# Finer sharing of a kernel's last groups, a copied column one step later, one mode copied instead of computed, and five filler matmuls

## The chip, the cores and the metric

The kernel runs on the 8 cores of one Trainium2 chip. Each core takes 2 of the 16 images and works without the others; there is no communication. The metric is the device time in microseconds of the slowest core, as a median over runs. Engines are named as in the profile: PE (TensorE), DVE (VectorE), ACT (ScalarE), POOL (GpSimd), SP (SyncE, which here only issues DMAs).

## The reference

The input is x, float32, of shape (16, 64, 128, 128). Two layers follow one another.

```python
# layer 0: Hartley transform, 20x20 low modes mixed over channels, transform back, blur, mask on columns
x_ht = fft2(x).real - fft2(flip(x)).imag
out_ht[:, :, :20, :20] = compl_mul2d(x_ht[:, :, :20, :20], w1)       # channels 64 -> 64
y = dht_2d(out_ht) / (H * W)
y = gaussian_smoothing_4d(y)                                        # 9 taps along images, channels, rows, columns
y = y * (abs(fftfreq(W)) <= 0.25)
# layer 1: a residual block
out = prelu(bn(conv3x3(bn(y), w1)), a1)
out = prelu(bn(conv3x3(out, w2)) + y, a2)
```

Only 20 x 20 modes come out of the first transform, and about half the columns of y (33 to 95) are zero after the mask, so the output there is one value per channel away from the edges.

## The kernel before, in words

**Transform.** While x streams in from HBM (32 blocks of 1.25 MB through a ring of five buffers), ACT and DVE split each block into a high and a low part and PE multiplies with the tables of the blur along images and of the transform along rows. What is left is turned (`turn_rows`) and transformed along the other axis by the matmuls of L1013, two for each of 21 indices e = 0 to 20 into two PSUM banks: the ten outer indices (0 to 4 and 16 to 20, `OUTER_MODES`) first, the eleven inner ones behind them. Index 20 uses the same data and the same table values as index 0, since tables and `tbuf` are taken modulo 20. A float32 matmul shows as two records in the trace, so the 42 matmuls are 84 records.

**Mixing.** ACT copies the outer indices to `hbuf` (L501, L502; semaphore `modes_out`), POOL and DVE form sums of mirrored entries (`sums_of_mirrored`, L298 and L299), and PE mixes the channels (L1030, 100 matmuls, 200 records). The sums for the inner indices follow in the same way and are needed only by the fifth of ten parts of the mixing.

**Back to columns.** `smooth_channels` (L1054) and `inverse_w` (L1078) make `u`, a table of column functions of the image. ACT writes its first part and a rounded copy (`u_evac_last`, L552 and L556), DVE the remainder (`u_rest`, L831), and then PE starts the first convolution (`conv1`, L1112). PE waits for that remainder in `conv1(0, ...)`, with `wait_ge(w_split, 2)` ahead of it.

**Groups.** From there each of the 2 images passes in 9 groups of 8 columns, 18 groups in all, numbered n = 9b + g, so the last is n = 17. In each step g PE runs `conv2` of group g and lifts, turns and splits later groups. `conv2(n)` is written in two parts: part 0 makes the middle products (12 matmuls, in two halves t = 0 and t = 1; the half t = 1 waits for `v_lo` of the group behind, or, in the last group of an image, for a kept copy of the first one, semaphore `wrapped`), part 1 the outer products and the residual (L1187), after which `conv_full` counts up. Behind them, for each n:

- ACT copies the middle products to `m12` (L626);
- POOL forms their sum and difference in `pq` (L392, L393, 256 elements each), for which the sum of group n - 1 must have been read (`y2_ready`); between these POOL writes the constant middle columns of the output (`fill`, L461);
- DVE adds `pq` and PSUM to `y2` (`sum2`, L875) and applies the last PReLU (`final_sum`, L885, `y3_ready`);
- the result, 128 partitions (2 column parities of 64 channels) by 4 column pairs by 128 rows, is scattered to the output buffer `obuf` in four pieces, one for each (row half, parity). ACT writes three (L602) and DVE one (L891); in the very last group each writes two. This happens in the step behind the group.

Each engine's queue is written out by hand. In step n DVE does: `lo` of group n + 2 (L857), the piece of group n - 1, `sum2(n)`, `final_sum(n)`. ACT does: `m12(n)`, then its pieces of group n - 1. Ahead of `lo` in step n = 15 (g = G - 3) DVE copies the kept column into place (L953, L954) and releases `wrapped`.

**Stores.** Output buffers of image 0 are stored while image 1 is computed. Image 1 (4 MB) is stored when the last group's pieces are done, four DMAs of 512 KB by SP and four by ACT.

Of the kernel before, what the change touches and what calls it, by code (L numbers as in the profile page):

```python
# [5 lines left out]
ACT = mybir.ActivationFunctionType  # L6
ALU = mybir.AluOpType
# [5 lines left out]
CORES, IMAGES, C, N, K = 8, 16, 64, 128, 20  # L13
B = IMAGES // CORES
R = 4
BI = B + 2 * R
KE = K + 1
# [26 lines left out]
WIDE = 128  # L44
# [4 lines left out]
MIX_ORDER = [i for k in range(KH // 2) for i in (k, KH - 1 - k)]  # L49
PCUT = (4, KH - 4)  # L50
OUTER = PCUT[0] + 1
OUTER_MODES = [e for e in range(KE) if e < OUTER or e >= KE - OUTER]
INNER_MODES = list(range(OUTER, KE - OUTER))


# [10 lines left out]
MODES_BANK = (5, 6)  # L66
# [9 lines left out]
G = 9  # L76
# [9 lines left out]
A_BANK, B_BANK, Z1_BANK, TURN_BANK = (0, 1, 2), 3, 4, 5  # L86
# [20 lines left out]

SCATTERED_BY_ACT, SCATTERED_BY_DVE = ((0, 0), (0, 1), (1, 0)), ((1, 1),)
SCATTERED_LAST_BY_ACT, SCATTERED_LAST_BY_DVE = ((0, 0), (0, 1)), ((1, 0), (1, 1))

SPARE_BANK = 7
BUSY_ROWS, BUSY_TURNED = 3, 3

# [5 lines left out]
def conv_seq_kernel(nc, x, wmix, wconv, pcol, prow, fwd, f2tab, cblur, ytab, lift, rowfun, ident, out):  # L123
    with ExitStack() as ctx:
# [6 lines left out]
        bank = ctx.enter_context(nc.psum_tensor("bank", [128, 8, 512], F32))  # L131
# [3 lines left out]
        ident_sb = sb("ident_sb", [128, 128])  # L135
# [23 lines left out]
        hbuf = sb("hbuf", [128, KE, KE], stack=first)  # L159
# [27 lines left out]
        pq = sb("pq", [128, 4, 2, N // 2])  # L187
        y2 = sb("y2", [128, 2, 512])
        y3 = sb("y3", [128, 2, 512])
# [69 lines left out]
        pq_ready = sem("pq_ready")  # L259
        conv_full = sem("conv_full")  # L260
        y2_ready = sem("y2_ready")
# [44 lines left out]
        def column_pieces(n, pieces):  # L306

            b, g = n // G, n % G
            e = 4 * g + 1
            for e0, ne in [(e, 4)] if g != 4 else [(e, 1), (e + 2, 2)]:  # L310
                w0 = 2 * e0 + 92 if e0 < EPAD else 2 * (e0 - EPAD - 1)
                q = (e0 - e) * N
                for half, par in pieces:
                    src = y3[par * C:(par + 1) * C, n % 2, q:q + ne * N].rearrange(
                        "p (e h) -> p e h", e=ne)[:, :, half * 64:half * 64 + 64]
                    dst = obuf[half * C:(half + 1) * C, b, :, w0 + par:w0 + par + 2 * ne - 1:2]
                    yield dst.rearrange("p h e -> p e h"), src, SIGN2[par * C:(par + 1) * C]
# [157 lines left out]
        def _(act):  # L475
# [10 lines left out]
            for n in range(NX):  # L486
# [12 lines left out]

            act.wait_ge(modes_full, 1)  # L500
            act.activation(hbuf[:, 0:OUTER, :], bank[:, MODES_BANK[0], 0:OUTER * KE].rearrange("p (i j) -> p i j", j=KE), ACT.Copy)  # L501
            act.activation(hbuf[:, KE - OUTER:KE, :], bank[:, MODES_BANK[0], OUTER * KE:2 * OUTER * KE].rearrange(  # L502
                "p (i j) -> p i j", j=KE), ACT.Copy).then_inc(modes_out, 1)
            act.wait_ge(modes_full, 2)
            act.activation(hbuf[:, OUTER:KE - OUTER, :], bank[:, MODES_BANK[1], 0:(KE - 2 * OUTER) * KE].rearrange(
# [92 lines left out]
            def columns(n):  # L598

                act.wait_ge(y3_ready, n + 1)  # L600
                for dst, src, sign in column_pieces(n, SCATTERED_LAST_BY_ACT if n == B * G - 1 else SCATTERED_BY_ACT):
                    last = act.activation(dst, src, ACT.Copy, scale=sign)  # L602
                last.then_inc(cols_out[0], 1)

# [77 lines left out]
        def _(dve):  # L682
# [196 lines left out]
            def final_sum(b, g):  # L879
# [4 lines left out]
                        dve.wait_ge(written, n - 1)  # L884
                dve.scalar_tensor_tensor(y3[:, n % 2], y2[:, n % 2], A2, y2[:, n % 2], ALU.mult, ALU.max).then_inc(y3_ready, 1)  # L885

            def columns(b, g):

                dve.wait_ge(y3_ready, G * b + g + 1)
                for dst, src, sign in column_pieces(G * b + g, SCATTERED_LAST_BY_DVE if G * b + g == B * G - 1 else SCATTERED_BY_DVE):  # L890
                    last = dve.tensor_scalar(dst, src, sign, None, ALU.mult)  # L891
                last.then_inc(cols_out[1], 1)

            def step(b, g, more):

                if 0 <= g + LO < more:
                    lo(b, g + LO)
                if g in (0, G):
                    yt_evac(b + g // G, TURN_Y_AT[0])
                elif g in TURN_Y_AT and more > G:  # L900
                    yt_evac(b + 1, TURN_Y_AT[g])
                if g + LA < more:
                    prelu1(b, g + LA)
                if g in YT_REST_AT and more > G:
                    yt_rest(b, YT_REST_AT[g])
                elif g == G - 1 and more > G:
                    yt_rest(b + 1, 0)
                if g > 0:
                    columns(b, g - 1)
                if g >= 0:  # L910
                    sum2(b, g)
                if g + LA < more:
                    pair_sums(b, g + LA)
                if g >= 0:
                    final_sum(b, g)

            yin_evac(YIN_BY[1][:2])
# [29 lines left out]
                if U_SPLIT_AT <= g < U_SPLIT_AT + ZK:  # L947
                    u_rest(1, g - U_SPLIT_AT)
            for g in range(1, G):
                if g == G - 3:  # L950

                    dve.wait_ge(kept, 1)
                    dve.tensor_copy(v_lo[:, VS], v_lo[:, VS + 1])  # L953
                    dve.tensor_copy(v_hi[:, VS], v_hi[:, VS + 1]).then_inc(wrapped, 1)  # L954
                step(1, g, G)
# [3 lines left out]
        def _(pe):  # L959
# [259 lines left out]
            inverse_w(0, range(3))  # L1219

            smooth_channels(range(YIN_FIRST, len(YIN_PIECES)))
            pe.wait_ge(w_split, 2)
            conv1(0, range(CONV1_START))
            turn_z(0, 0)
# [135 lines left out]
```

## Time and profile before

| | |
|---|---|
| median of 3 runs | 341.54 us (341.32 to 342.0) |
| the profiled execution | 339.72 us |
| its slowest core, number 7 | span 338.1 us |
| spans of the eight cores | 335.5 to 338.1 us |
| busy on core 7: PE, DVE, ACT, POOL | 87%, 71%, 63%, 33% of the span |
| HBM traffic | 50.87 MB read, 8.39 MB written on core 7 |

Up to about 140 us the kernel waits for x from HBM, up to about 270 us PE is nearly always busy, then DVE, POOL and ACT set the pace up to 322.5 us, and at the end there are 15.6 us in which only DMAs run. The profiled execution is 1.82 us below the median of the runs, and 1.6 us lie around its longest span.

### The profile page before, as it was taken

The numbers are of one execution on the slowest core, as the hardware profiler recorded it, in microseconds if no ns is written. First come the engines' busy times: TensorE is split into PE (matmuls) and PEld (weight loads), VectorE is DVE, ScalarE is ACT, GpSimd is POOL, SyncE is SP. The second block draws the span as 40 slices with busy tenths as digits, with TensorE's granted clock in tenths as the row PEclk, the third lists the DMA queues.
The fourth block names the chain that finished last, engine by engine and source line by source line (L and its number), as shares of the span: only waits on it lengthen the run. The fifth ranks groups of instructions, "written<-read, shape, count | busy, mean of one in ns | idle before, by whom it ended". The sixth has DMA issues, their size and how long they took to land.

```text
span 338.1 us, 6915 instructions; the slowest of 8 cores (335.5 to 338.1 us)
## 1 busy us (share of the span) xinstructions
PE 293.2 (87%) x2322; PEld 280.8 (83%) x2322; DVE 240.9 (71%) x350; ACT 213.9 (63%) x318; POOL 112.0 (33%) x124
## 2 busy tenths in 40 slices
PE   0799998999998999999997999999999999968500
PEld 0799988998998989899987898999999998958500
DVE  0578887887897888656475248998886887979600
ACT  2667766767767767111126469799998998857610
POOL 8000000000000000031883038466465469997500
PEclk9999999999999999999999799999999999997955
DMA  5999999999999999997000000000000026650078
GB/s 140 330 337 334 334 336 342 320 319 344 336 330 346 333 319 320 337 329 258 3 2 2 1 0 2 2 0 4 0 2 0 3 46 159 172 126 0 3 189 307
DMA packets 13546, 59.70 MB, mean 177 GB/s; under 512 B 1740, under 2 KB 2504, under 8 KB 12488
## 3 DMA queue, kind: packets, MB, share of 16 engines
q1 hardware_dynamic: 13192, 57.16, 52.4%
q10 hardware_dynamic: 320, 2.10, 1.8%
q8 instruction: 20, 0.33, 0.4%
q14 instruction: 14, 0.11, 0.1%
HBM read 50.87 MB, written 8.39 MB: 175 GB/s over the span
## 4 chain that ended last, share of the span: by engine, by line
PE 36%; DMA 33%; DVE 7%; POOL 7%; ACT 6%; issue 5%; SPq 0%; POOLq 0%; DVEq 0%; ACTq 0%
DMA ring<-in_x_dram 33%; PE bank L1162 8%; PE bank L1112 7%; PE bank L1030 7%; PE bank L1148 3%; PE bank L1013 3%; DVE x_lo L745 3%; ACT x_hi L492 3%; PE bank L1078 3%; PE bank L1187 2%; POOL v_f L384 2%; ACT obuf L602 1%; PE bank L1124 1%; POOL v_f L382 1%; POOL pq L392 1%
## 5 line engine op out<-in xcount | busy, mean ns | idle before, releaser
L745 DVE TENSOR_TENSOR x_lo<-ring,x_hi 128x1280 fp32r<-128x1280 f32 (+1 forms) x65 | 95.0, 1467 | 17.7 <-ACT x_hi L492 17.0
L492 ACT ACTIVATE x_hi<-ring 128x1280 fp32r<-128x1280 f32 (+1 forms) x65 | 81.7, 1259 | 39.8 <-DMA ring<-in_x_dram 39.3
L993 PE MATMUL bank<-x_hi,fwd_split 128*80 128x256 f32 x640 | 86.2, 285 | 15.4 <-ACT x_hi L492 15.2
L993 PEld LDWEIGHTS bank<-x_hi,fwd_split 128*80 128x80 f32 x640 | 77.5, 151 | 19.6 <-issue 19.5
L298 POOL TENSOR_TENSOR xx<-hbuf 64x40 f32<-64x40 f32 (+1 forms) x8 | 2.7, 337 | 141.2 <-ACT hbuf L502 138.3
L1162 PE MATMUL bank<-v_hi,w_hi 128*128 128x256 f32 x144 | 43.0, 298 | 6.3 <-DVE v_lo L857 3.4
L602 ACT ACTIVATE obuf<-y,coef 64x256 f32<-64x256 f32 (+2 forms) x59 | 41.3, 700 | 8.1 <-DVE y L885 7.6
L999 PE MATMUL bank<-x_lo,fwd_split 128*80 128x256 f32 x320 | 44.5, 285 | 0.0
L1162 PE MATMUL bank<-v_hi,w_lo 128*128 128x256 f32 x144 | 41.0, 285 | 0.0
L1162 PE MATMUL bank<-v_lo,w_hi 128*128 128x256 f32 x144 | 40.8, 284 | 0.0
L999 PEld LDWEIGHTS bank<-x_lo,fwd_split 128*80 128x80 f32 x320 | 37.6, 149 | 0.0
L1162 PEld LDWEIGHTS bank<-v_hi,w_hi 128*128 128x128 f32 x144 | 27.7, 193 | 7.6 <-issue 7.3
L382 POOL TENSOR_TENSOR v_f<-act_f 128x512 f32<-128x512 f32 x18 | 22.3, 1240 | 25.2 <-DVE act_f L842 25.2
L1162 PEld LDWEIGHTS bank<-v_lo,w_hi 128*128 128x128 f32 x144 | 27.9, 193 | 0.3
L392 POOL TENSOR_TENSOR pq<-m 128x256 f32<-128x256 f32 x18 | 19.0, 1055 | 27.1 <-ACT m L626 26.6
L1162 PEld LDWEIGHTS bank<-v_hi,w_lo 128*128 128x128 f32 x144 | 27.7, 192 | 0.0
L857 DVE TENSOR_TENSOR v_lo<-v_f,v_hi 128x1024 fp32r<-128x1024 f32 x18 | 26.0, 1443 | 1.4 <-ACT v_hi L615 1.0
L842 DVE SCALAR_TENSOR_TENSOR act_f<-neg,coef,bank 128x512 f32<-128x512 f32 x18 | 13.4, 743 | 15.4 <-ACT neg L596 15.3
L1030 PE MATMUL bank<-xx,ring 128*128 128x112 f32 x200 | 22.5, 275 | 0.0
L1030 PEld LDWEIGHTS bank<-xx,ring 128*128 128x128 f32 x200 | 22.4, 192 | 0.0
L735 DVE COPY tbuf<-bank 128x160 f32<-128x160 f32 x32 | 14.4, 449 | 10.0 <-PE bank L973 10.0
L615 ACT ACTIVATE v_hi<-v_f 128x1024 fp32r<-128x1024 f32 x18 | 19.0, 1057 | 2.2 <-PE bank L1187 1.6
(128 smaller groups left out, 505.6 us busy)
## 6 DMA issues: line engine op xcount, KB each, us to landing
ring<-in_x_dram SPq DMA_DIRECT2D x63, 640.0 KB, 16.8
ring<-in_wmix_dram SPq DMA_DIRECT2D x10, 640.0 KB, 19.0
out_dram<-obuf SPq DMA_DIRECT2D x12, 512.0 KB, 5.7
out_dram<-obuf ACTq DMA_DIRECT2D x4, 512.0 KB, 10.9
w_f<-in_wconv_dram SPq DMA_DIRECT2D x1, 768.0 KB
f_sb<-in_f2tab_dram SPq DMA_DIRECT2D x1, 487.0 KB, 17.3
ring<-in_x_dram SPq DMA_DIRECT2D x1, 384.0 KB, 15.9
prow_sb<-in_prow_dram SPq DMA_DIRECT2D x1, 320.0 KB, 16.5
```

Of the source, the lines that this page charges most:

```text
L382: pool.tensor_tensor(v[:, :, 0:4:3, :], a[:, :, 0:N].rearrange("p e (h s) -> p e s h", s=2), a[:, :, 2:2 + N].rearrange("p e (h s) -> p e ...
L392: pool.tensor_tensor(pq[:, :, 0], m12[:, :, 0], m12[:, :, 1], ALU.add)
L492: act.activation(x_hi[:, n % 2, part], ring[:, n % XR, part], ACT.Copy).then_inc(x_hi_ready, 1)
L602: last = act.activation(dst, src, ACT.Copy, scale=sign)
L615: last = act.activation(v_hi[:, at:at + 4], v_f[:, (G * b + j) % AR], ACT.Copy)
L745: dve.tensor_tensor(x_lo[:, n % 2, part], ring[:, n % XR, part], x_hi[:, n % 2, part].bitcast(F32), ALU.subtract).then_inc(x_lo_ready, 1)
L857: last = dve.tensor_tensor(v_lo[:, at:at + 4], v_f[:, n % AR], v_hi[:, at:at + 4].bitcast(F32), ALU.subtract)
L993: pe.matmul(full, fwd_split[:, t, i * NF:i * NF + BF], x_hi[:, n % 2, i * XW:(i + 1) * XW], start=i + t == 0, stop=False)
L999: last = pe.matmul(full, fwd_split[:, 0, i * NF:i * NF + BF], x_lo[:, n % 2, i * XW:(i + 1) * XW], start=False, stop=i == BI - 1)
L1030: last = pe.matmul(flat[:, at:at + MIX_WIDE], ring[:, n % XR, m * 128:(m + 1) * 128], xx[cut][:, x_at:x_at + MIX_WIDE], start=True, stop=True)
L1112: last = pe.matmul(bank[:, z_bank(b, n), 0:12 * NP], w[:, 2 * kh + t, :], v[:, 12 * k + t:12 * k + t + 12, :], start=m == 0, stop=m == len ...
L1162: last = pe.matmul(halves[m], w[:, 2 * m + t, :], v[:, at:at + 4, m, :], start=t == 0 and k == 0 and m == ms[0], stop=t == 1 and k == 2 an ...
```

## The change

Five edits:

1. From group 14 on (`EVEN_FROM = B * G - 4`) ACT and DVE scatter two pieces each; before, this held for group 17 alone.
2. In the last group `sum2` and `final_sum` are done in two row halves each (`last_sums`), `y3_ready` counts up at each half, so ACT, whose two pieces are of the first half, waits for the first half only and DVE for both. `y3_ready` reaches 19 in place of 18.
3. The kept column is copied ahead of `lo`'s place in step n = 16 (g = G - 2) and not in step n = 15.
4. Index 20 is no longer computed: `OUTER_MODES` has nine entries. ACT fills the row of index 20 in `hbuf` from the PSUM columns of index 0 in a copy of 21 elements, the third copy beside one of 105 and one of 84.
5. Five float32 matmuls of 128 columns (`BUSY_SMOOTHED`), whose result nobody reads, are put behind the last `smooth_channels`, ahead of the waits of `conv1`.

```diff
-OUTER_MODES = [e for e in range(KE) if e < OUTER or e >= KE - OUTER]
+OUTER_MODES = [e for e in range(K) if e < OUTER or e >= KE - OUTER]
+EVEN_FROM = B * G - 4
-BUSY_ROWS, BUSY_TURNED = 3, 3
+BUSY_ROWS, BUSY_TURNED, BUSY_SMOOTHED = 3, 3, 5
...
-            act.activation(hbuf[:, KE - OUTER:KE, :], bank[:, MODES_BANK[0], OUTER * KE:2 * OUTER * KE].rearrange(
+            act.activation(hbuf[:, K:KE, :], bank[:, MODES_BANK[0], 0:KE].rearrange("p (i j) -> p i j", j=KE), ACT.Copy)
+            act.activation(hbuf[:, KE - OUTER:K, :], bank[:, MODES_BANK[0], OUTER * KE:(2 * OUTER - 1) * KE].rearrange(
                 "p (i j) -> p i j", j=KE), ACT.Copy).then_inc(modes_out, 1)
...
-                for dst, src, sign in column_pieces(n, SCATTERED_LAST_BY_ACT if n == B * G - 1 else SCATTERED_BY_ACT):
+                for dst, src, sign in column_pieces(n, SCATTERED_LAST_BY_ACT if n >= EVEN_FROM else SCATTERED_BY_ACT):
...
+            def last_sums():
+                n, g = B * G - 1, G - 1
+                dve.wait_ge(pq_ready, n + 1)
+                dve.wait_ge(conv_full, n + 1)
+                dve.wait_ge(y3_ready, n - 1)
+                for half in range(2):
+                    part = slice(half * 32, half * 32 + 32)
+                    dve.tensor_tensor(y2[:, n % 2].rearrange("p (e h s) -> p e s h", e=4, s=2)[:, :, :, part], pq[:, :, :, part],
+                                      bank[:, A_BANK[g % 3], :].rearrange("p (e s h) -> p e s h", e=4, s=2)[:, :, :, part],
+                                      ALU.add).then_inc(y2_ready, 1)
+                for written in cols_out:
+                    dve.wait_ge(written, n - 1)
+                for half in range(2):
+                    dve.wait_ge(y2_ready, n + 1 + half)
+                    y, y_out = (t[:, n % 2].rearrange("p (e h) -> p e h", e=4)[:, :, half * 64:half * 64 + 64] for t in (y2, y3))
+                    dve.scalar_tensor_tensor(y_out, y, A2, y, ALU.mult, ALU.max).then_inc(y3_ready, 1)
...
-                dve.wait_ge(y3_ready, G * b + g + 1)
-                for dst, src, sign in column_pieces(G * b + g, SCATTERED_LAST_BY_DVE if G * b + g == B * G - 1 else SCATTERED_BY_DVE):
+                n = G * b + g
+                dve.wait_ge(y3_ready, n + 1 + (n == B * G - 1))
+                for dst, src, sign in column_pieces(n, SCATTERED_LAST_BY_DVE if n >= EVEN_FROM else SCATTERED_BY_DVE):
...
-                if g == G - 3:
+                if g == G - 2:
                     dve.wait_ge(kept, 1)
                     dve.tensor_copy(v_lo[:, VS], v_lo[:, VS + 1])
                     dve.tensor_copy(v_hi[:, VS], v_hi[:, VS + 1]).then_inc(wrapped, 1)
...
             smooth_channels(range(YIN_FIRST, len(YIN_PIECES)))
+            for _ in range(BUSY_SMOOTHED):
+                pe.matmul(bank[:, TURN_BANK, 0:WIDE], ident_sb[:, :], ident_sb[:, :], start=True, stop=True)
             pe.wait_ge(w_split, 2)
```

## Rows read from the trace of the kernel before

**Rows 1.** The page, part 2: granted TensorE clock in 40 slices of 8.45 us.

```profile
PEclk9999999999999999999999799999999999997955
```

**Rows 2.** Span and mean granted clock of core 4.

```profile
core 4: 337.8 us, clock 0.966
```

**Rows 3.** The chain that ended last, core 7: start us, us, what.

```profile
140.81 9.57 PE bank L1013 x84
150.38 22.36 PE bank L1030 x200
...
185.56 7.30 PE bank L1112 x24
```

**Rows 4.** Timeline at the modes, core 7, POOL: the last sum of the outer indices.

```profile
148.13 0.27 POOL L299 TENSOR_TENSOR xx<-hbuf 64x40 f32<-64x40 f32 x1
```

**Rows 5.** Timeline of PE at the first conv1, core 7: start us, us, instruction.

```profile
182.87 0.83 PE L1054 MATMUL bank<-cblur_sb,mixed 128*128 128x128 f32 x6
...
192.70 0.60 PE L1124 MATMUL bank<-ident_sb,z 128*126 128x128 f32 x4
```

**Rows 6.** The same of core 0, with the idle time ahead.

```profile
185.36 0.46 PE L1112 MATMUL bank<-u_hi,w_hi 128*128 128x504 f32 x1 [1.86 <-DVE u_lo L831]
...
190.94 0.60 PE L1124 MATMUL bank<-ident_sb,z 128*126 128x128 f32 x4
```

**Rows 7.** Windows, core 0 and then core 7: us; PE, PEld, DVE, ACT, POOL busy; clock; DMA.

```profile
186.00:190.00 4.00, 4.00 (x19) 3.28 (x18) 1.86 (x5) 1.83 (x5) 0.00 (x0) 1.00 0.01 2
...
186.00:190.00 4.00, 4.00 (x13) 3.15 (x12) 2.06 (x5) 1.09 (x2) 0.00 (x0) 0.57 0.01 2
```

**Rows 8.** Timeline, core 4 and then core 7: the last stores that ACT issues.

```profile
321.00 6.37 ACTq L322 DMA_DIRECT2D out_dram<-obuf  x4
...
322.54 5.86 ACTq L322 DMA_DIRECT2D out_dram<-obuf  x4
```

**Rows 9.** Timeline of DVE, core 7, from the kept column's copies to the end.

```profile
308.43 0.83 DVE L954 CAST v_hi<-v_hi 128x256 fp32r<-128x256 f32 x1
309.18 1.75 DVE L857 TENSOR_TENSOR v_lo<-v_f,v_hi 128x1024 fp32r<-128x1024 f32 x1
310.97 1.03 DVE L891 TENSOR_SCALAR obuf<-y,coef 64x256 f32<-64x256 f32 x1
312.03 0.69 DVE L875 TENSOR_TENSOR y<-pq,bank 128x512 f32<-128x512 f32 x1
312.96 1.31 DVE L885 SCALAR_TENSOR_TENSOR y<-y,pcol_sb 128x512 f32<-128x512 f32 x1 [0.24 <-DVE y L875]
...
317.32 0.45 DVE L891 TENSOR_SCALAR obuf<-y,coef 64x256 f32<-64x256 f32 x1
319.18 0.69 DVE L875 TENSOR_TENSOR y<-pq,bank 128x512 f32<-128x512 f32 x1 [1.41 <-POOL pq L393]
320.11 0.75 DVE L885 SCALAR_TENSOR_TENSOR y<-y,pcol_sb 128x512 f32<-128x512 f32 x1 [0.24 <-DVE y L875]
```

**Rows 10.** Timeline of ACT, core 7, the last groups.

```profile
314.37 2.32 ACT L602 ACTIVATE obuf<-y,coef 64x256 f32<-64x256 f32 x3 [1.58 <-DVE y L885]
316.71 0.60 ACT L626 ACTIVATE m<-bank 128x512 f32<-128x512 f32 x1
...
320.95 1.45 ACT L602 ACTIVATE obuf<-y,coef 64x256 f32<-64x256 f32 x2 [1.44 <-DVE y L885]
```

**Rows 11.** Timeline of POOL, core 7: two sums and the constant columns.

```profile
313.68 1.19 POOL L393 TENSOR_TENSOR pq<-m 128x256 f32<-128x256 f32 x1
314.81 1.13 POOL L461 COPY obuf<-obuf 128x928 f32<-128x928 f32 x1
...
318.22 0.72 POOL L393 TENSOR_TENSOR pq<-m 128x256 f32<-128x256 f32 x1
```

**Rows 12.** Timeline of PE, core 7: conv2 of group 16, then of group 17.

```profile
311.08 0.36 PE L1162 MATMUL bank<-v_hi,w_hi 128*128 128x256 f32 x1 [0.51 <-DVE v_lo L857]
...
314.70 0.28 PE L1162 MATMUL bank<-v_hi,w_hi 128*128 128x256 f32 x1
```

More of the change, by code:

```diff
@@ L909, in step @@
                     columns(b, g - 1)
-                if g >= 0:
+                if (b, g) == (B - 1, G - 1):
+                    last_sums()
+                elif g >= 0:
                     sum2(b, g)
@@ L913, in step @@
                     pair_sums(b, g + LA)
-                if g >= 0:
+                if g >= 0 and (b, g) != (B - 1, G - 1):
                     final_sum(b, g)
```

## The prediction

> **What bounds the kernel now.** I read the page's clock line first, then the spans of the cores, the chain that ended last, and then the timelines of the three stages that the diff touches. What counts is the slowest core, so each term is asked for that core too.
>
> Of the 40 slices one in the middle has a granted clock digit of 7, at 186 to 194 us [rows 1]. The reader is to see that this is the place where PE starts `conv1` behind a wait, and that it is core 7's alone: in 186 to 190 us core 7 has 0.57 of the clock, core 0 and, in rows like its, the six others have 1.00 [rows 7], so core 7 ran most of that stretch at 1.2 GHz and not 2.4. Both had been idle for the same 1.86 us [rows 6] (core 7 from 182.87 + 0.83 = 183.70 to 185.56 [rows 3, 5]). What it cost: from the first L1112 to the first L1124 core 7 took 192.70 - 185.56 = 7.14 us [rows 3, 5], core 0 190.94 - 185.36 = 5.58 us [rows 6]. That is 1.56 us, and it is still there at the end: core 7 issues its last stores at 322.54, core 4 at 321.00 [rows 8], 1.54 us apart. Yet the spans differ by 0.3 us only, 338.1 against 337.8 [rows 2], since core 4's stores take 16.8 us and core 7's 15.6.
>
> The chain has the modes' matmuls (84 records in 9.57 us) directly ahead of the mixing (200 in 22.36) [rows 3]: there PE sets the pace. From 306 us the chain changes engine nearly every instruction, between DVE, ACT and POOL. Each runs its written order, so I followed the queues [rows 9 to 11].
>
> **The modes.** One record takes 9.57 / 84 = 0.114 us; index 20 is two matmuls, four records: 0.46 us. ACT's third copy is hidden: the outer sums end at 148.13 + 0.27 = 148.40, the mixing starts at 150.38 [rows 3, 4], 2 us of cover, less 0.46, against a copy that costs some tenths (the nearest ACT row, 128 x 512, takes 0.60 [rows 10]; bound 0 to 0.6). Without that cover it would cost at most this. Everything behind shifts together. Term: -0.46 us on each core, bounds 0 (if something else holds the mixing) to -0.46.
>
> **The fillers.** Six records of 128 columns take 0.83 us [rows 5], so ten take about (0.83 - 0.28) / 5 x 9 + 0.28 = 1.3 us and fill 183.70 to 185.0. PE isn't needed until 185.56, so they cost nothing; were that cover gone, up to 1.3 us. What is left idle is 0.6 us where it was 1.9. Low clock after the wait should be gone, and a core that had it gets 1.56 us back. In the profiled execution that is core 7 alone, and core 4 then sets the end: -0.3 us.
>
> For the median it may be more. The same idle time lowered the clock on one core and not on seven, so which core it meets will change from execution to execution. Had it been core 4, its span would be 337.8 + 1.56 = 339.4, 1.26 above 338.1. The runs' median is 341.54 - 339.72 = 1.82 us above the profiled execution, and such a hit explains most of it. I take it that it does: bounds of this term 0 and -1.56 against the median, chosen -1.56, the end that the 1.82 is nearer to.
>
> The Trainium skill (TensorE: Matmul & The Clock Gate, "Why this matters for your kernels") puts the idle time from which the clock drops above this 1.86 us. By that rule fillers would find nothing to save, as in the first rival below; core 7's row of 0.57 speaks against it, the seven other cores for it.
>
> **The last groups.** Rows say first how DVE and POOL meet. A scatter piece on DVE takes 0.45 us alone and 1.03 beside POOL, `final_sum` 0.75 and 1.31 [rows 9]; POOL's half of `pq` 0.72 and 1.19 [rows 11]. Laid over each other, the ends fit if such instructions run one at a time and the engines take turns; a piece that has waited needs some 0.25 more, a `final_sum` 0.55, the `pq` half 0.6, `lo` 1.1, POOL's fill 0.85, a copy of the kept column 0.15 (308.43 + 0.83 = 309.26 behind POOL's first half). `sum2`, which reads PSUM, keeps its 0.69. With this I go through DVE's queue, on core 7's old clock:
>
> - Step 15: the two copies leave, so `lo` starts at 308.3 in place of 309.18 and ends at 309.4; the `pq` half behind it at 310.0. Two pieces of group 14, each behind a `pq` half: 310.3 and 311.1. `sum2(15)` 311.15 to 311.85, before 312.03: 0.9 earlier. PE no longer waits 0.51 for `lo` [rows 12].
> - `final_sum(15)` 312.1 to 312.85 (before 314.27).
> - Now the copies, each behind a `pq` half of group 16: 313.6 and 314.35, then `wrapped`. PE would want it at 314.70 - 0.5 = 314.2 [rows 12] and gets it at 314.5: waits 0.3.
> - Step 16: POOL's fill runs in front, to 315.2; two pieces of group 15: 315.45 and 315.9. `sum2(16)` 315.9 to 316.6.
> - ACT has its two pieces of group 15 done at 314.45. Before, three of 2.32 us ended at 316.69 and held `m12(17)`, which started at 316.71 [rows 10]. Now it waits for PE: the half t = 1 from 314.5, and 1.1 us from there (as from 311.08 to `m12(16)`): 315.6, ends 316.2. That is 1.1 us gained.
> - But `pq(17)` also needs `sum2(16)` read, 316.6: it starts at 316.85 in place of some 317.5 and alternates with `final_sum(16)`, which ends by 318.0. `pq(17)` is ready at 318.9 to 319.3.
> - DVE then has two pieces of group 16, one behind a `pq` half: they end at 319.35. `last_sums` starts there. Before, `sum2(17)` started at 319.18 after DVE had waited 1.41 for `pq` [rows 9].
>
> So the wait for `pq` goes and the DVE queue takes its place: three added pieces, and two copies moved from where PE's wait was their cover to between `final_sum(15)` and `sum2(16)`. +0.15 us. What the halves give: before, ACT's last pieces started at 320.95, 1.77 after 319.18 [rows 9, 10]. Now two sums of 256 elements (nearest: 0.42 to 0.45, half of 0.69 plus fixed time) 0.8, then one half `final_sum` (between 0.38 and 0.75; 0.5 taken) and 0.1 to the start: 1.4. ACT starts at 320.75, ends at 322.2 with its 1.45; DVE's second half and two pieces of 0.45 end at 322.05. Before: 322.40. Term: -0.2 us. From above, if DVE gets all of its pieces at 0.45 undisturbed and only `m12(17)` counts: -1.1 - 0.3 = -1.4. From below, every added piece at 1.03: +1.3.
>
> The Trainium skill (GPSIMD Engine Reference, "Key points") states that both engines share SBUF interfaces when a Vector instruction has two SBUF inputs or uses both ports. It says the same of the added pieces, which have one SBUF input, as the 1.03 does; priced as undisturbed the sum here would be the -1.4.
>
> The stores behind keep their 15.6 to 16.8 us.
>
> **Sum.** On the profiled execution: -0.3 - 0.46 - 0.2 = -0.96, 338.8 us from 339.72. On the median of runs: 341.54 - 1.56 - 0.46 - 0.2 = 339.3 us, 0.65% less.
>
> **Rivals.**
> - *The fillers give only what they give in the profiled execution* (the runs' extra 1.82 us isn't the low clock). For: one core in eight had it, and span and time of a run are different things. Against: the size fits. 341.54 - 0.96 = 340.6. Chance 0.22.
> - *DVE keeps ahead.* POOL and DVE meet less than I laid out, `m12(17)` sets the end: term -1.4 for -0.2. 338.1. For: the 1.41 us that DVE waited. Against: it had one piece at a time then. 0.13.
> - *The DVE queue costs more than I laid out.* Added pieces at 1.03, with copies between: `sum2(16)` at 317.3, `last_sums` at 320.9: +1.7 there, -0.4 from the halves, +1.3. 341.54 - 1.56 - 0.46 + 1.3 = 340.8. 0.12.
> - *The other side: the DVE queue alone makes it slower.* As before, but the halves also lose, since four instructions take the place of two (4 x 0.45 - 1.44 = +0.36), and the fillers' place is not where the runs lose: +1.7 + 0.36 = +2.1, with -0.76 for the rest as in the profiled execution: +1.3, 342.9. It decides once ACT's last pieces start more than 1.4 us later than 320.95 less the shift. Against: DVE's 1.41 us of wait takes most of it. 0.05.
> - Forecast as above: 0.48.
>
> **Numbers.** 339.3 us; the range from 338.0 (the second rival's 338.1 is in it) to 341.0 (past the first and third) leaves out under 2 in 10, the last rival and what I overlook. Its own range as the likeliest alone is 338.8 to 339.9. The three runs span 0.2%, 0.68 us, about what a measurement can tell from no change. Faster by more: the forecast, the second rival, and four fifths of the first and third, less some for what I overlook: 0.81. Within: 0.13. Slower: 0.06.
>
> **What would show it.** Modes: 80 records, L1030 0.46 us sooner after the first L1013. Fillers: ten records on `ident_sb`, and no core below 1.00 at `conv1`, 5.6 us from L1112 to L1124 on all. Last groups: DVE without a wait for `pq` ahead of the last sums and `sum2(16)` later against the start of step 15 than before; `m12(17)` ahead of it by a us; ACT's pieces 1.4 us behind the first half sum. Wrong would be: a core still at half clock there, DVE pieces at 0.45 throughout, or a wait on `wrapped` of over 1 us.

## The result, and the profile after

The change takes the kernel from a median of 341.50 us (eight runs, 341.05 to 343.56) to 339.43 us (eight runs, 338.91 to 340.35). The medians lie 2.1 us apart. The ratio, 0.9933 with a 95% interval of 0.9912 to 0.9954, makes it some 2.3 us less, between 1.6 and 3.0. The forecast was 339.3. Executions of 349 to 364 us, which some of the programs below show, belong to a slower state of the chip and are left out of every median and ratio.

The profiled execution took 339.44 us, against 339.72 before, so on that pair of executions almost nothing is seen of this difference. The page of core 2, the slowest, begins as follows (the clock line is its 40 slices):

```profile
span 337.9 us, 6931 instructions; the slowest of 8 cores (335.6 to 337.9 us)
PEclk9999999999999999999999999999999999997955
```

The 7 that stood in the middle [rows 1] is gone. The chain of core 2 (start us, us, what) answers to [rows 3]:

```profile
141.69 9.12 PE bank L1037 x80
150.81 22.36 PE bank L1054 x200
...
185.99 5.74 PE bank L1136 x24
```

The modes have 80 records in place of 84. `conv1` (L1136) takes 5.74 us where core 7 took 7.30. The timeline of PE on core 2 shows its start (the last bracket of a row is the idle time ahead and what ended it), and answers to [rows 5, 6]; below it the window of [rows 7] on this core:

```profile
183.29 0.83 PE L1078 MATMUL bank<-cblur_sb,mixed 128*128 128x128 f32 x6
183.96 1.28 PE L1248 MATMUL bank<-ident_sb 128*128 128x128 f32 x10
185.99 0.46 PE L1136 MATMUL bank<-u_hi,w_hi 128*128 128x504 f32 x1 [0.74 <-DVE u_lo L833]
...
191.57 0.60 PE L1148 MATMUL bank<-ident_sb,z 128*126 128x128 f32 x4
```

```profile
186.00:190.00 4.00, 4.00 (x18) 3.31 (x19) 2.50 (x6) 2.27 (x5) 0.00 (x0) 1.00 0.01 2
```

The ten filler records take 1.28 us, 0.74 us stay idle where 1.86 were, and the first turn follows 5.58 us behind `conv1`. All eight cores have the clock 1.00 here.

DVE's timeline on core 2 answers to [rows 9], with one difference of clocks: core 2's time plus 0.95 is that of core 7 before, with both laid on `sum2(14)` (L877 at 305.68 here).

```profile
305.68 0.69 DVE L877 TENSOR_TENSOR y<-pq,bank 128x512 f32<-128x512 f32 x1
...
307.28 1.22 DVE L859 TENSOR_TENSOR v_lo<-v_f,v_hi 128x1024 fp32r<-128x1024 f32 x1
308.53 1.56 DVE L913 TENSOR_SCALAR obuf<-y,coef 64x256 f32<-64x256 f32 x2
310.12 0.69 DVE L877 TENSOR_TENSOR y<-pq,bank 128x512 f32<-128x512 f32 x1
311.05 0.75 DVE L887 SCALAR_TENSOR_TENSOR y<-y,pcol_sb 128x512 f32<-128x512 f32 x1 [0.24 <-DVE y L877]
311.72 0.83 DVE L977 CAST v_lo<-v_lo 128x256 fp32r<-128x256 f32 x1
312.47 0.83 DVE L978 CAST v_hi<-v_hi 128x256 fp32r<-128x256 f32 x1
313.33 1.51 DVE L913 TENSOR_SCALAR obuf<-y,coef 64x256 f32<-64x256 f32 x2
314.88 0.69 DVE L877 TENSOR_TENSOR y<-pq,bank 128x512 f32<-128x512 f32 x1
315.81 1.19 DVE L887 SCALAR_TENSOR_TENSOR y<-y,pcol_sb 128x512 f32<-128x512 f32 x1 [0.24 <-DVE y L877]
317.10 1.17 DVE L913 TENSOR_SCALAR obuf<-y,coef 64x256 f32<-64x256 f32 x2
318.31 0.75 DVE L898 TENSOR_TENSOR y<-pq,bank 128x256 f32<-128x256 f32 x2
318.98 0.87 DVE L906 SCALAR_TENSOR_TENSOR y<-y,pcol_sb 128x256 f32<-128x256 f32 x2
```

From 305.68 on DVE has no idle time that another engine ends: each row starts as the one before ends, or 0.24 behind it on DVE's own `y`. The 1.41 us in which it waited for `pq` [rows 9] are full of work. ACT on core 2, which answers to [rows 8, 10]:

```profile
314.54 0.60 ACT L628 ACTIVATE m<-bank 128x512 f32<-128x512 f32 x1 [1.13 <-PE bank L1186]
317.09 1.47 ACT L604 ACTIVATE obuf<-y,coef 64x256 f32<-64x256 f32 x2 [1.95 <-DVE y L887]
319.55 1.46 ACT L604 ACTIVATE obuf<-y,coef 64x256 f32<-64x256 f32 x2 [0.99 <-DVE y L906]
321.14 6.41 ACTq L323 DMA_DIRECT2D out_dram<-obuf  x4
```

The last pieces of ACT start 319.55 - 318.31 = 1.24 us behind the first half sum, in place of 1.77.

One table for both kernels and for the experiments measures the end on every core from the start of `sum2(14)`, which takes out all that happened before it. The numbers are starts, and the end of ACT's last piece, in us. Where a kernel's cores fall into groups, both are given with their counts.

| kernel | `sum2(15)` | `sum2(16)` | `m12(17)` | last sum | ACT's end |
|---|---|---|---|---|---|
| before | 5.40 | 8.52 | 10.08 | 12.53 | 15.77 |
| after | 4.44 | 9.20 to 9.26 | 9.49 (six), 8.85 (two) | 12.53, 12.63 | 15.23 (six), 15.33 (two) |
| pieces_only | 5.88 | 9.96 | 9.43 | 13.38 | 16.62 |
| copy_only | 4.40 | 8.70 to 8.79 | 8.83 (five), 9.46 (three) | 11.77, 12.39 | 14.99 (five), 15.62 (three) |
| halves_only | 5.40 | 8.52 | 10.08 | 12.53 | 15.23 |
| copy_halves | 4.40 | 8.70 to 8.77 | 8.82 (three), 9.46 (five) | 11.76, 12.38 | 14.70 (three), 15.08 (five) |
| act_copy | 4.40 | 7.68 | 8.53 | 11.03 | 13.73 (eight) |

(pieces_only is given without one core, and halves_only without three, whose clock was low a second time in this stretch and whose last pieces end 0.64 to 1.45 us later; more on them below.) From before to after the tail is 0.44 us shorter on core 2, and 0.44 to 0.55 over all cores.

Core 2 is one of the two cores of after on which `m12(17)` comes at 8.85. On the other six PE waits far longer for the kept column. Core 0, where `sum2(14)` starts at 305.56:

```profile
313.97 0.35 PE L1186 MATMUL bank<-v_hi,w_hi 128*128 128x256 f32 x1 [1.66 <-DVE v_hi L978]
```

On core 2 this wait is 0.38 us and on core 1 it is 0.33, on the six others 1.65 to 1.71.

### The profile page after: what moved, and what is told of

Its sections match the earlier page's. It is cut to its first block, busy times and chain, and to the rows that moved or that the text cites. A ratio compares the mean times of both kernels' runs of the same rounds, so it can differ in the third digit from the quotient of the medians.

```text
span 337.9 us, 6931 instructions; the slowest of 8 cores (335.6 to 337.9 us)
## 1 busy us (share of the span) xinstructions
PE 292.0 (86%) x2328; PEld 279.6 (83%) x2328; DVE 243.2 (72%) x355; ACT 211.8 (63%) x316; POOL 112.9 (33%) x124
## 4 chain that ended last, share of the span: by engine, by line
PE 42%; DMA 27%; DVE 8%; POOL 7%; issue 6%; ACT 4%; SPq 2%; DVEq 0%; POOLq 0%; ACTq 0%
DMA ring<-in_x_dram 27%; PE bank L1186 8%; PE bank L1054 7%; PE bank L1136 6%; PE bank L1017 5%; PE bank L1172 3%; PE bank L1102 3%; PE bank L1037 3%; DVE x_lo L747 3%; PE bank L1023 2%; PE bank L1211 2%; ACT x_hi L493 2%; POOL v_f L385 2%; SPq L337 2%; DVE obuf L913 2%
## 5 line engine op out<-in xcount | busy, mean ns | idle before, releaser
L604 ACT ACTIVATE obuf<-y,coef 64x256 f32<-64x256 f32 (+2 forms) x56 | 39.1, 698 | 8.9 <-DVE y L887 7.4
L393 POOL TENSOR_TENSOR pq<-m 128x256 f32<-128x256 f32 x18 | 20.4, 1132 | 26.1 <-ACT m L628 23.9
```

What stands on the lines that cost most here:

```text
L393: pool.tensor_tensor(pq[:, :, 0], m12[:, :, 0], m12[:, :, 1], ALU.add)
```

## The experiments

Each kernel is the one before, or the one after, with the edit that its diff shows. The fillers' products are read by nobody. Ratios are against runs of the kernel before on the same chip.

**The fillers alone.**

```diff
-BUSY_ROWS, BUSY_TURNED = 3, 3
+BUSY_ROWS, BUSY_TURNED, BUSY_SMOOTHED = 3, 3, 5
...
+            for _ in range(BUSY_SMOOTHED):
+                pe.matmul(bank[:, TURN_BANK, 0:WIDE], ident_sb[:, :], ident_sb[:, :], start=True, stop=True)
```

> The kernel before with the five filler matmuls alone. My account (the idle time ahead of conv1 puts the clock at its lower level on some core in most executions): no core below 1.00 of the clock between 183 and 190 us, every core 5.6 us from the first conv1 matmul to the first turn, and a median about 1.5 us below before (ratio 0.9955). Rival (the extra time of the runs has another cause): at most -0.3 us, ratio 0.999 to 1.000.

Measured: a median of 340.09 us against 341.31, ratio 0.9972 (0.9950 to 0.9994), some 1.0 us less, between 0.2 and 1.7. No core has a clock under 1.00 at `conv1`, but three have it later, behind `sum2(14)` (below). By itself this interval still holds both the forecast's 1.56 us and the first rival's 0.3.

**After without the fillers.**

```diff
-BUSY_ROWS, BUSY_TURNED, BUSY_SMOOTHED = 3, 3, 5
+BUSY_ROWS, BUSY_TURNED, BUSY_SMOOTHED = 3, 3, 0
```

> The changed kernel without the fillers. My account: modes 0.46 and last groups 0.2 to 0.5 us remain, so -0.7 to -0.9 us against before (ratio 0.9975), and in most executions a core at the lower clock at conv1, 7.1 us long there. Rival: within 0.3 us of the changed kernel, ratio 0.9935 to 0.995.

Measured: 340.66 us over nine executions, ratio 0.9991 (0.9962 to 1.0020). With the fillers it was 0.9933, against its own runs of the kernel before. The difference of the two ratios is 0.58%, 2.0 us, and with both intervals it stays between 0.8 and 3.2 (root of the squares of 0.21% and 0.29%: 0.36%). That leaves out 0.3 us. Core 4 of this kernel had the low clock; its timeline of PE, and the window of its slow stretch:

```profile
186.54 0.46 PE L1136 MATMUL bank<-u_hi,w_hi 128*128 128x504 f32 x1 [1.86 <-DVE u_lo L833]
...
188.14 0.62 PE L1136 MATMUL bank<-u_hi,w_hi 128*128 128x504 f32 x1
188.56 0.62 PE L1136 MATMUL bank<-u_lo,w_hi 128*128 128x504 f32 x1
...
191.37 0.39 PE L1136 MATMUL bank<-u_hi,w_lo 128*128 128x504 f32 x1
191.60 0.39 PE L1136 MATMUL bank<-u_hi,w_hi 128*128 128x504 f32 x1
...
193.67 0.60 PE L1148 MATMUL bank<-ident_sb,z 128*126 128x128 f32 x4
```

```profile
187.60:191.00 3.40, 3.40 (x10) 2.71 (x9) 1.44 (x5) 0.64 (x2) 0.00 (x0) 0.53 0.00 0
```

A matmul of 504 columns starts every 0.42 us in this stretch and every 0.23 us around it. From the first L1136 to the turn it is 7.13 us in place of 5.58: the same 1.55 us as on core 7 before. This core made the span, 341.6 us, where core 2, with the next longest, had 338.3; 1.55 us of that come from here, and some 1.6 us more from the stretches behind the first turn (114.85 us to `sum2(14)` for 114.1, and ACT's end at 16.10 for 15.24).

**How often it falls.** Seven profiled executions had no fillers there (before, no_fill, and the five kernels tail_only, modes_only, pieces_only, copy_only, halves_only). The low clock at `conv1` was on 1, 1, 5, 2, 3, 4 and 5 of their 8 cores: 21 of 56, and in every execution at least one. In six with five fillers it was on none of 48. So the one core of the profiled execution before was the low end.

What such an event is worth in the slowest core's time can be estimated from the spans of fill_only's 12 runs, in which the cores differ by a standard deviation of 1.1 us. With 1.55 us added to each core at a chance of 21 in 56, the slowest core becomes 1.0 us slower in the mean, since the core that is hit is often not the slowest.

**Edits to the last groups, together.** After, with the fillers and the modes' edit undone:

```diff
-BUSY_ROWS, BUSY_TURNED, BUSY_SMOOTHED = 3, 3, 5
+BUSY_ROWS, BUSY_TURNED, BUSY_SMOOTHED = 3, 3, 0
...
-OUTER_MODES = [e for e in range(K) if e < OUTER or e >= KE - OUTER]
+OUTER_MODES = [e for e in range(KE) if e < OUTER or e >= KE - OUTER]
```

> The kernel before with edits 1 to 3 alone (pieces, halves, kept column). By the queue laid out in the prediction: from the start of sum2(14) to the end of ACT's last piece 15.3 us against 15.8 before, last sums directly behind DVE's pieces of group 16 with no wait for pq; median -0.2 to -0.5 us (ratio 0.9985 to 0.9995). Rival (DVE keeps ahead): 14.4 us and -1.4 us.

Measured: 340.82 us over ten executions, ratio 1.0002 (0.9984 to 1.0020). In the trace the end lies 15.22 to 15.35 us behind `sum2(14)`, as in after, so the 0.45 us are there; the runs' interval of 0.6 us to either side doesn't show them, with five cores at the low clock in the profiled execution.

**The modes alone.**

```diff
-OUTER_MODES = [e for e in range(KE) if e < OUTER or e >= KE - OUTER]
+OUTER_MODES = [e for e in range(K) if e < OUTER or e >= KE - OUTER]
...
+            act.activation(hbuf[:, K:KE, :], bank[:, MODES_BANK[0], 0:KE].rearrange("p (i j) -> p i j", j=KE), ACT.Copy)
...
```

> The kernel before with index 20 copied alone. Expected: 80 records in 9.1 us in place of 84 in 9.6, the mixing starts 0.46 us sooner after the first of them, median -0.46 us (ratio 0.9986). Rival (something else holds the mixing): no change there.

Measured: 340.80 us, ratio 0.9987 (0.9958 to 1.0015). The mixing starts 8.98 us behind the modes' first matmul on all cores, before 9.42: 0.45 us. But some of it is given back (below).

The three ratios of edits made alone multiply to 0.9961, the changed kernel has 0.9933. The gap is no larger than the intervals of the four together allow (0.45%), so the runs neither show nor exclude that the edits help one another.

**The three tail edits, one at a time.** Each was run once, so its time says little, and the table's distances within the trace are what counts.

```diff
-                for dst, src, sign in column_pieces(n, SCATTERED_LAST_BY_ACT if n == B * G - 1 else SCATTERED_BY_ACT):
+                for dst, src, sign in column_pieces(n, SCATTERED_LAST_BY_ACT if n >= B * G - 4 else SCATTERED_BY_ACT):
...
-                for dst, src, sign in column_pieces(G * b + g, SCATTERED_LAST_BY_DVE if G * b + g == B * G - 1 else SCATTERED_BY_DVE):
+                for dst, src, sign in column_pieces(G * b + g, SCATTERED_LAST_BY_DVE if G * b + g >= B * G - 4 else SCATTERED_BY_DVE):
```

> The kernel before with the scatter pieces of groups 14 to 16 two and two alone; times from the start of sum2(14), before in brackets. If DVE's queue is the bound once it has more pieces: sum2(15) 5.8 (5.40), sum2(16) 9.4 (8.5), m12(17) 9.2 (10.1), last sum 12.8 (12.5), end of ACT's last piece 16.0 (15.8): a loss although m12(17) comes earlier. Rival (ACT's three pieces ahead of m12 are the bound): last sum 11.6, end 14.9.

Measured: 341.85 us in the one run; the tail ends at 16.62, 0.85 us later than before. `m12(17)` is 0.65 us earlier, but the last sum doesn't wait for it. DVE's timeline of core 0 says why:

```profile
314.24 1.83 DVE L891 TENSOR_SCALAR obuf<-y,coef 64x256 f32<-64x256 f32 x2
...
317.02 1.18 DVE L885 SCALAR_TENSOR_TENSOR y<-y,pcol_sb 128x512 f32<-128x512 f32 x1 [0.24 <-DVE y L875]
318.31 1.17 DVE L891 TENSOR_SCALAR obuf<-y,coef 64x256 f32<-64x256 f32 x2
319.51 0.69 DVE L875 TENSOR_TENSOR y<-pq,bank 128x512 f32<-128x512 f32 x1
```

The queue is full with two pieces a step, and each pair costs up to 1.83 us beside POOL.

```diff
-                if g == G - 3:
+                if g == G - 2:
 
                     dve.wait_ge(kept, 1)
```

> The kernel before with the kept column's copies one step later alone; from the start of sum2(14). By the queues: sum2(15) 4.4 (5.40), m12(17) 8.9 (10.1), last sum 11.5 (12.5), end of ACT's last piece 14.75 (15.8): this edit alone gives a microsecond. Rival (the copies hold back what is behind them as much as they free): 15.6 to 15.9.

Measured: 340.76 us in the one run; the tail ends 0.78 us earlier than before on five cores and 0.15 on three.

```diff
 (after, without fillers and the modes' edit)
-EVEN_FROM = B * G - 4
+EVEN_FROM = B * G - 1
...
-                if g == G - 2:
+                if g == G - 3:
```

> The kernel before with the last sums in halves alone. Last sum at 12.5 from sum2(14) as before, ACT's last pieces 1.25 behind it in place of 1.77, their end 15.25 in place of 15.77. Rival (four instructions for two cost as much as they save): 15.7 to 15.9.

Measured: 341.12 us in the one run. The last sum starts at 12.53 as before, ACT 1.24 behind it, the end is 0.54 us earlier. Alone the three give +0.85, -0.78 or -0.15, and -0.54. Their sum is -0.47 with the first value of the moved copy and +0.16 with the second; together they give -0.44 to -0.55. That -0.47 fits is no proof that they add up: six of after's cores have the order that goes with -0.15 (`m12(17)` at 9.49), and end at -0.54 all the same.

**After without the two and two split.** If the pieces are what costs, the other two edits do better without them.

```diff
-EVEN_FROM = B * G - 4
+EVEN_FROM = B * G - 1
```

> The changed kernel with three and one again for groups 14 to 16 (EVEN_FROM at the last group). If the added pieces on DVE take back what the moved copies gave: last sum 11.5 from sum2(14) against 12.55 in the changed kernel, end of ACT's last piece 14.6 against 15.25, and the median 0.6 us below the changed kernel's (ratio to before 0.9915). Rival (two and two helps): 15.3 or more.

Measured: 338.77 us, ratio 0.9929 (0.9908 to 0.9950); the tail ends at 14.70 on three cores and at 15.08 on five, 0.15 to 0.6 us ahead of after. The runs don't tell it from after (0.9933).

**Copies to ACT.** DVE's queue is the bound and ACT has waits of 0.9 to 1.95 us between its instructions, so ACT takes the kept column's two copies, one step earlier again.

```diff
 (on copy_halves; DVE's two copies leave)
+                if (b, g) == (B - 1, G - 3):
+                    act.wait_ge(kept, 1)
+                    act.wait_ge(conv_full, G * b + g)
+                    act.activation(v_lo[:, VS], v_lo[:, VS + 1].bitcast(F32), ACT.Copy)
+                    act.activation(v_hi[:, VS], v_hi[:, VS + 1].bitcast(F32), ACT.Copy).then_inc(wrapped, 1)
```

> The changed kernel with three and one pieces for groups 14 to 16 and the kept column copied by ACT in step 15 (behind its pieces of group 14) in place of DVE. If DVE's queue is what delays sum2(16): its start falls from 8.7 to about 7.9 from sum2(14), last sum 11.1, end of ACT's last piece 13.9 to 14.1 against 14.7 (15.25 in the changed kernel), with 0.6 more on cores whose clock falls around conv2(15). Rival (ACT or PE then holds the end): 14.6 or more.

Measured: 337.68 us (336.80 to 338.49), ratio 0.9880 (0.9854 to 0.9905). The tail ends at 13.73 on all eight cores, 2.04 us ahead of before. This version beats both kernels. On core 6, ACT's timeline and then DVE's:

```profile
309.64 0.42 ACT L641 ACTIVATE v_lo<-v_lo 128x256 fp32r<-128x256 f32 x1
309.96 0.40 ACT L642 ACTIVATE v_hi<-v_hi 128x256 fp32r<-128x256 f32 x1
...
317.79 1.46 ACT L604 ACTIVATE obuf<-y,coef 64x256 f32<-64x256 f32 x2 [0.62 <-DVE y L911]
```

```profile
313.19 0.69 DVE L882 TENSOR_TENSOR y<-pq,bank 128x512 f32<-128x512 f32 x1 [0.73 <-POOL pq L394]
...
316.55 0.75 DVE L903 TENSOR_TENSOR y<-pq,bank 128x256 f32<-128x256 f32 x2 [0.73 <-POOL pq L394]
```

A copy of the kept column takes 0.42 us on ACT. On DVE it took 0.83 at this place, but that holds a wait: one of the two copies of the kernel before, on core 7, took

```profile
308.23 0.28 DVE L953 CAST v_lo<-v_lo 128x256 fp32r<-128x256 f32 x1
```

So ACT isn't the faster engine for it; what the move does is to take the copies out of DVE's full queue and out of its turns with POOL. DVE waits for `pq` again, 0.73 us: POOL's sums end last now.

**Why copy_halves has two ends.** In some of its cores PE's clock was below full between `sum2(14)` and the end, and I took that for the cause of the 15.08. Seven fillers in `conv2` of groups 14 and 15 were to make all cores end at 14.70.

```diff
                 products((1, 2), 0)
+                if b == B - 1 and g in (G - 4, G - 3):
+                    for _ in range(7):
+                        pe.matmul(bank[:, TURN_BANK, 0:WIDE], ident_sb[:, :], ident_sb[:, :], start=True, stop=True)
```

> The changed kernel with three and one pieces for groups 14 to 16, and seven filler matmuls more in conv2 of groups 14 and 15 ahead of the wait between its halves, where PE idles 2.1 to 2.4 us. If the lower clock after these waits is what parts the cores into ends of 14.7 and 15.1 from sum2(14): all eight cores at 14.7, none below 1.00 of the clock between 290 and 315 us, and a median 0.2 to 0.4 us lower than without (ratio to before 0.992). Rival (the fillers only delay conv2): ends at 15.1 or later.

> Both of the other two together. If the two gains are independent: all eight cores end ACT's last piece 13.9 to 14.1 after sum2(14) starts, 1.8 us sooner than before, median ratio to before 0.989 to 0.990.

Measured: tail_fill 338.87 us, ratio 0.9917 (0.9894 to 0.9941), act_copy_tail_fill 337.89 us, ratio 0.9888 (0.9863 to 0.9914). No core of tail_fill is below full clock there, and all eight end at 15.09, none at 14.70. My theory fell, and with the opposite sign. act_copy_tail_fill ends at 13.58 on one core and at 13.71 to 13.74 on the others, as act_copy does without these fillers, so they gain nothing there either. The rows of copy_halves show what decides. Core 0, which ends at 14.68, DVE and then POOL:

```profile
310.05 0.75 DVE L887 SCALAR_TENSOR_TENSOR y<-y,pcol_sb 128x512 f32<-128x512 f32 x1 [0.24 <-DVE y L877]
310.72 0.83 DVE L977 CAST v_lo<-v_lo 128x256 fp32r<-128x256 f32 x1
311.48 0.82 DVE L978 CAST v_hi<-v_hi 128x256 fp32r<-128x256 f32 x1
...
310.37 1.03 POOL L393 TENSOR_TENSOR pq<-m 128x256 f32<-128x256 f32 x1 [0.58 <-ACT m L628]
```

Core 2, which ends at 15.07:

```profile
310.45 1.19 DVE L887 SCALAR_TENSOR_TENSOR y<-y,pcol_sb 128x512 f32<-128x512 f32 x1 [0.24 <-DVE y L877]
311.56 0.81 DVE L977 CAST v_lo<-v_lo 128x256 fp32r<-128x256 f32 x1
312.29 1.04 DVE L978 CAST v_hi<-v_hi 128x256 fp32r<-128x256 f32 x1
...
310.35 0.74 POOL L393 TENSOR_TENSOR pq<-m 128x256 f32<-128x256 f32 x1 [0.17 <-DVE y L877]
```

On core 2 `m` is ready sooner, POOL starts its half of `pq(16)` 0.10 us ahead of DVE's `final_sum(15)`, and it is `final_sum` that waits (1.19 for 0.75). The copies behind it end 0.6 us later against `sum2(14)`, and so do `conv2` of group 17 and `m12(17)`. On core 0 DVE is 0.32 us ahead and POOL waits. In after both orders occur too, but DVE's full queue hides them: the last sum starts at 12.53 and 12.63.

The order follows PE's clock. Seven kernels have the copies on DVE in step 16 (after, no_fill, tail_only, copy_only, copy_halves, tail_fill, fill_2). On 19 of their 56 cores the clock was below full between 0.5 and 2.5 us behind `sum2(14)`; `m12(16)` came about 0.5 us later there (4.69 to 4.85 for 4.24 to 4.26 on all but two cores), and all 19 have the early copies. None of the other 37 has.

**A second place where the clock falls.** In the kernels with the copies still in step 15 PE waits for `lo` in `conv2` of group 16. Core 0 of fill_only, PE and then the window behind that wait:

```profile
310.09 0.35 PE L1162 MATMUL bank<-v_hi,w_hi 128*128 128x256 f32 x1 [1.90 <-DVE v_lo L857]
```

```profile
311.50:313.50 2.00, 2.00 (x11) 2.00 (x11) 1.65 (x3) 0.42 (x2) 1.51 (x2) 0.50 0.00 0
```

Between 4.5 and 9 us behind `sum2(14)` the clock was low on 0, 3, 1, 1 and 3 of the 8 cores of before, fill_only, modes_only, pieces_only and halves_only, 8 of 40, and on none of 72 in the nine kernels in which DVE no longer makes the copies in step 15. It came behind 0 of 19 waits of about 0.5 us, 4 of 17 of 1.8 to 1.95 us, and 4 of 4 of 3.0 us, and cost 0.64 to 1.45 us at the end of ACT's last piece. Moving the copies therefore takes away a random cost as well (shown by the counts; the executions are one of each kernel), which neither the prediction nor the table's -0.44 holds. How much of the runs' difference it makes was not measured.

**Two fillers for five.**

```diff
-BUSY_ROWS, BUSY_TURNED, BUSY_SMOOTHED = 3, 3, 5
+BUSY_ROWS, BUSY_TURNED, BUSY_SMOOTHED = 3, 3, 2
```

> The changed kernel with two of its five fillers at conv1. Idle time of PE there 1.4 us in place of 0.74 (five) or 1.86 (none). If any shortening of the idle time helps: no core of eight below 1.00 at conv1; if it takes more busy work: one to three cores of eight with a lower clock there, as without fillers.

Measured: 338.96 us in the one run. PE is idle for 1.42 us ahead of `conv1`, and no core of eight fell there. At a rate of 21 in 56, eight cores without a fall would be a chance of 0.02 if cores were independent, which one execution can't show; it speaks for two fillers being enough and doesn't settle it.

## Why the prediction was right, point by point

- **The modes: -0.46.** Measured -0.45 up to the start of the mixing, on all cores, and nothing is lost up to `conv1`, which starts 35.35 us behind it in both kernels. The prediction went on that everything behind shifts together, and here it missed. From the first turn to `sum2(14)` the kernels without this edit take 113.85 to 114.02 us on all but four cores, those with it 114.00 to 114.15 on all but four (seven of these exceptions take 0.7 to 0.9 us more, one takes 0.4 less): 0.15 us are given back. The first place where it is seen is one ACT step 40 us behind the first turn. Core 1 before, then core 3 after:

```profile
230.92 0.60 ACT L596 ACTIVATE neg<-bank 128x512 f32<-128x512 f32 x1 [0.24 <-PE bank L1148]
231.41 0.59 ACT L587 ACTIVATE zt<-bank 126x512 f32<-126x512 f32 x1
```

```profile
230.73 0.60 ACT L598 ACTIVATE neg<-bank 128x512 f32<-128x512 f32 x1 [0.24 <-PE bank L1172]
231.44 0.60 ACT L589 ACTIVATE zt<-bank 126x512 f32<-126x512 f32 x1
```

  From `neg` to `zt` it is 0.49 us in the one and 0.71 in the other, with the same instructions around. All 48 cores of the six kernels without the edit have 0.49 or 0.50, all 64 of the eight with it 0.72 or 0.73, so it comes with the edit. The net of the edit is -0.3. What holds ACT there stays open.

- **The fillers: 1.56 us per hit is right, the full price against the median is too much.** The price of a hit is right: 1.55, within 0.03, on every core that fell. That the runs' excess of 1.82 us over the profiled execution was this, and not noise, was chosen from one core in eight. The runs bear it out: between 0.2 and 1.7 us alone, between 0.8 and 3.2 in the presence of the other edits, and 1.56 is in both. But so is the 1.0 us of the estimate above, which fits the 1.0 of fill_only, and it is the better figure for this term. What is left of the whole difference once -0.3 and -0.45 are taken off, 1.3 us by the medians and 1.55 by the ratio, can't decide, with an interval of 0.7 to either side. With 1.0 the terms make -1.75 us, where 2.1 (medians) or 2.3 (ratio, 1.6 to 3.0) were measured; the second place where the clock falls is one candidate for the rest. So part of the hit on 339.3 is luck. The first rival, 0.3 us, is out by the second interval. The idle left was forecast at 0.6 and is 0.74. The Trainium skill (TensorE: Matmul & The Clock Gate, "Why this matters for your kernels") would have found nothing to save at 1.86 us of idle time; 21 of 56 cores say otherwise, and the measurement decides.

- **The walk through DVE's queue.** Laid on the old clock (core 2 plus 0.95), forecast and measured: `lo` 308.3 and 308.23; `sum2(15)` 311.15 and 311.07; `final_sum(15)`'s end 312.85 and 312.75; the copies' end 314.35 and 314.25; `sum2(16)` 315.9 and 315.83; `m12(17)` 315.6 and 315.49; `final_sum(16)`'s end 318.0 and 317.95; the last sums 319.35 and 319.26. PE's wait for `wrapped` was forecast at 0.3 and is 0.38. Nine steps fall within 0.12 us on core 2, and core 1 is like it. On the six other cores the walk missed in the middle. There POOL's half of `pq(16)` went ahead of `final_sum(15)` and not behind it, the copies ended at 8.26 behind `sum2(14)` where 7.72 was forecast, PE waited 1.65 to 1.71 us for `wrapped` where 0.3 was forecast, and `m12(17)` started at 9.49 where 8.97 was forecast. The prediction had named a wait on `wrapped` of over 1 us as a sign of being wrong, and on these cores it was. The term survives it because DVE's queue, and not `m12(17)`, ended last: the two pieces behind the copies took 0.92 us on core 0 (1.51 on core 2), `sum2(16)` came at 9.25 (forecast 9.27), and the last sums at 12.53 (forecast 12.72). The measured ends rule out the second rival (last sums at `m12(17)`'s pace, -1.4) and the third (added pieces at 1.03 each, +1.3). The fourth, slower, needed that as well. That the added pieces take turns with POOL rests on the rows (1.03 beside POOL, 0.45 alone); the condition of both ports, in the rule that the prediction cites beside it, is one that no trace shows met or not.

- **The halves: mis-sized.** From the first half sum to ACT's start I took 1.4 us; it is 1.24 on all cores of after. Two half sums took 0.75 for my 0.8, and ACT started 0.57 behind the start of `final_sum`'s halves, for 0.6. The rest is in how ends of rows overlap with the next start. So the tail gave -0.44 where the forecast had -0.2: -0.09 in the queue and -0.16 in the halves. The 0.15 of the modes makes up for a part of it: the tight hit of 339.3 on 339.4 owes something to misses of opposite sign.

- **The profiled execution: forecast 338.8, measured 339.44.** The terms from the modes on hold. From the modes' first matmul to the last stores, core 4 before took 321.00 - 140.88 = 180.12 us, and core 2 after 321.14 - 141.67 = 179.47: -0.65 us, for -0.66 forecast (-0.45, +0.26 given back between these two cores, and -0.44 come near it). What differs is the time at which the modes began, 141.67 for 140.88, behind a stretch that the change doesn't touch.

- **What the sum hid.** Two of the three tail edits gain, the third loses: without the two and two split the tail would have ended up to 0.6 us sooner. The prediction priced the three added pieces and the moved copies as one term, and couldn't see it. The random cost behind the wait for `lo` it couldn't see either: in the profiled execution before, none of the eight cores paid it.

## What to carry to other kernels

Where two engines take turns at a shared path, write down each one's queue and lay single-run prices and waiting prices over each other; on two cores of eight it gave nine times to a tenth of a us here. Then hold it against all cores: on the other six two instructions had met in the other order. When such a queue is full, take work to an engine outside it, even one that is no faster at it (0.42 us on ACT, 0.28 to 1.04 on DVE). A random event on some of eight cores counts at a good part of its price in the slowest core's time (about 1.0 of 1.55 us here, estimated), so look for it on all cores and in several executions.

## What the runs showed of the hardware

- PE's clock fell to about half (0.53 granted over 3.4 us, near the 1.2 GHz level) behind an idle stretch of 1.86 us on 21 of 56 cores, never behind 0.74 us (48 cores) nor 1.42 us (8 cores). The idle time is the same on the cores that fell and on those of the same kernel that didn't. In `conv2` of group 16 it fell behind 4 of 17 waits of 1.8 to 1.95 us and 4 of 4 of 3.0 us.
- A faster engine made the tail slower: with PE at full clock behind `sum2(14)`, POOL got in ahead of DVE by 0.1 us and the end came 0.4 us later (15.09 for 14.70).
- Which of POOL and DVE goes first can change between cores at nearly the same relative starts (`lo` 0.33 or 0.38 us behind `pq` on cores 0 and 2 of before): at one place early in the second image (224 us) POOL's half of `pq` takes 1.0 us and DVE's `lo` 1.76 on some cores, 2.2 and 1.2 on others, in both kernels.
